# Reordering the instruction streams of four fused graph layers, with the seams ordered engine by engine

### What does this kernel compute?

```python
h = maximum(layernorm(x), 0); x = x + L0(h, adj)   # 4-head attention, masked by adj, projection, layernorm with gamma, beta
h = maximum(layernorm(x), 0); x = x + L1(h, adj)   # graph attention: softmax over m of leaky(e1[n]+e2[m]), masked; weighted sum of h@W; elu
h = maximum(layernorm(x), 0); x = x + L2(h, adj)   # per kind k of edge: leaky((h*a_k) @ h.T); the kind that adj names is chosen; sigmoid; @ h + bias
h = maximum(layernorm(x), 0); x = x + L3(h, adj)   # graph attention again, softmax over the other axis; elu
```

### What does the change do?

The arithmetic and the buffers are the same; only the order of instructions on the engines differs. Within a step, the first layer's orders change in small places on PE, DVE, ACT and POOL. The second and fourth layer share one function: DVE does the masked scores before the moments of the next batch, ACT does the peaks after two of four rises, and POOL does the update and the adjacency load before the norm. In the third layer, ACT makes the normalised rows h_new after its first gate instead of after its third, and takes in the turned rows ahead of the first scores; PE turns two tiles of codes before the first products and the last tile after the last; DVE updates x after the first choice instead of the second; POOL adds the bias before its products. At the seams `steps_in_order` has a list for each engine, and a step can be split by stage (`stages`).

```diff
-    return [Batch(t - lag) if 0 <= t - lag < BATCH else None for lag in range(lags)]
+def found_at(t, lags, stages):
+
+    return [Batch(t - lag) if 0 <= t - lag < BATCH and (stages is None or lag in stages) else None
+            for lag in range(lags)]
 
...
@@ -736,10 +737,18 @@
 
         def step(found):
             b0, b3, done = found[0], found[3], found[ELU + 1]
+            if done:
+                update(done)
+            if b0 and not last_layer:
+                if b0.n >= 2:
+                    pool.wait_ge(s["masked"], b0.n - 1)
+                else:
+                    pool.wait_ge(ahead["masked"], BATCH - 1 + b0.n)
+                pool.dma_start(adj[:, b0.par, :].rearrange("p (t m) -> p t m", m=NODES),
+                               adj_in[b0.n:b0.n + 1, :, :].rearrange("b (t p) m -> p (b t) m", p=P)
+                               ).then_inc(adj_got[b0.par], 16)
             if b0:
                 norm.on_pool(nc, pool, b0, s["xn_ready"], b0.n - 1)
-            if done:
-                update(done)
             if b0:
                 if b0.n >= 2:
...
@@ -933,30 +934,30 @@
             if b2:
                 rises(b2.n, 1)
             if b2:
-                rises(b2.n, 2)
-            if b2:
-                rises(b2.n, 3)
-            if b2:
                 peaks(b2.n)
-            if b1:
-                rectify(b1.n)
             if turn:
                 evacuate(turn.n, 0)
+            if b1:
+                rectify(b1.n)
             if last:
                 exp_of_negatives(last.n)
             if b2:
+                rises(b2.n, 2)
+            if b2:
                 exponentials(b2.n, 0)
+            if b2:
+                rises(b2.n, 3)
+            if b2:
+                exponentials(b2.n, 1)
+            if b2:
+                exponentials(b2.n, 2)
             if turn:
                 evacuate(turn.n, 2)
-            if b2:
-                exponentials(b2.n, 1)
-            if b2:
-                exponentials(b2.n, 2)
+            if b1:
+                copy_values(b1.n)
             if b2:
                 exponentials(b2.n, 3)
-            if b1:
-                copy_values(b1.n)
-        return lambda t: step(found_at(t, LAGS))
+        return lambda t, stages=None: step(found_at(t, LAGS, stages))
...
@@ -1082,13 +1083,18 @@
     s = {n: k.sem(n) for n in names.split()}
 
     def on_sp(sp):
-        return lambda t: None
+        return lambda t, stages=None: None
 
     def on_pool(pool):
         def step(found):
             b0, b1, b2, b3 = found
             if b0:
                 norm.on_pool(nc, pool, b0, s["h_new_ready"], b0.n - 1)
+            if b1:
+                pool.wait_ge(s["hT_ready"], b1.n + 1)
+                pool.wait_ge(s["hhi_ready"], b1.n + 1)
+                nc.gpsimd.tensor_tensor(hlo[:, b1.par, :], hT[:], hhi[:, b1.par, :].bitcast(F32),
+                                        ALU.subtract).then_inc(s["hlo_ready"], 1)
             if b0:
                 if b0.n >= 2:
                     pool.wait_ge(s["adjT_psum"], 4 * (b0.n - 1))
@@ -1097,11 +1103,12 @@
                 pool.dma_start(adj[:, b0.par, :].rearrange("p (t m) -> p t m", m=NODES),
                                adj_in[b0.n:b0.n + 1, :, :].rearrange("b (t p) m -> p (b t) m", p=P)
                                ).then_inc(adj_got[b0.par], 16)
-            if b1:
-                pool.wait_ge(s["hT_ready"], b1.n + 1)
-                pool.wait_ge(s["hhi_ready"], b1.n + 1)
-                nc.gpsimd.tensor_tensor(hlo[:, b1.par, :], hT[:], hhi[:, b1.par, :].bitcast(F32),
-                                        ALU.subtract).then_inc(s["hlo_ready"], 1)
+            if b2:
+                if b2.n == 0:
+                    pool.wait_ge(c["late_got"], c["late_count"])
+                pool.wait_ge(s["h_new_ready"], b2.n + 1)
+                nc.gpsimd.tensor_tensor(by_tile(x_rows(X, b2)), by_tile(x_rows(X, b2)), over_tiles(c["bias2"][:]), ALU.add
...
@@ -1159,12 +1160,12 @@
                 norm.on_dve(nc, dve, x_tiles(X, b0), b0)
             if b2:
                 choose(b2, 0)
-            if b2:
-                choose(b2, 1)
             if b3:
                 dve.wait_ge(s["pv_done"], b3.n + 1)
                 dve.wait_ge(s["bias_added"], b3.n + 1)
                 nc.vector.tensor_tensor(x_rows(X, b3), psO[:], x_rows(X, b3), ALU.add).then_inc(s["x_updated"], 1)
+            if b2:
+                choose(b2, 1)
             if b2:
...
@@ -1217,18 +1218,18 @@
 
         def step(found):
             b0, b1, b2, b3 = found
-            if b2:
-                take_first(b2, 0)
+            if b1:
+                if due(16 * (b1.n - 1)):
+                    act.wait_ge(s["score_psum"], 16 * (b1.n - 1))
+                act.wait_ge(s["hT_psum"], b1.n + 1)
+                nc.scalar.activation(hhi[:, b1.par, :], psH[:], ACT.Copy).then_inc(s["hhi_ready"], 1)
             if b1:
                 act.wait_ge(s["hT_psum"], b1.n + 1)
                 if due(4 * b1.n):
                     act.wait_ge(s["haT_ready"], 4 * b1.n)
                 nc.scalar.activation(hT[:], psH[:], ACT.Copy).then_inc(s["hT_ready"], 1)
-            if b1:
...
@@ -1236,39 +1237,39 @@
                 for kd in range(KINDS):
                     nc.scalar.activation(ahi[:, b1.par, kd, :], psH[:], ACT.Copy, scale=w["a"][:, kd:kd + 1]
                                          ).then_inc(s["ahi_ready"], 1)
+            if b2:
+                take_first(b2, 1)
             if b1:
                 codes_of(b1, 0)
-            if b1:
-                codes_of(b1, 1)
-            if b2:
-                take_first(b2, 1)
-            if b2:
-                gates(b2, 0)
             if b1:
                 if due(b1.n - 1):
                     act.wait_ge(s["pv_done"], b1.n - 1)
                 act.wait_ge(s["h_new_ready"], b1.n + 1)
                 nc.scalar.activation(h[:, b1.par, :], h_new[:], ACT.Copy).then_inc(s["h_ready"], 1)
+            if b1:
+                codes_of(b1, 1)
             if b2:
                 take_first(b2, 2)
             if b2:
-                gates(b2, 1)
-            if b1:
-                codes_of(b1, 2)
-            if b1:
-                codes_of(b1, 3)
-            if b2:
-                take_first(b2, 3)
-            if b2:
-                gates(b2, 2)
+                gates(b2, 0)
             if b0:
                 if due(b0.n):
                     act.wait_ge(s["hT_psum"], b0.n)
                     act.wait_ge(s["h_ready"], b0.n)
                 norm.apply(nc, act, h_new, x_tiles(X, b0), b0, ACT.Relu).then_inc(s["h_new_ready"], 1)
+            if b1:
+                codes_of(b1, 2)
+            if b2:
+                take_first(b2, 3)
+            if b2:
+                gates(b2, 1)
+            if b1:
+                codes_of(b1, 3)
+            if b2:
+                gates(b2, 2)
             if b2:
                 gates(b2, 3)
-        return lambda t: step(found_at(t, LAGS))
+        return lambda t, stages=None: step(found_at(t, LAGS, stages))
...
@@ -1342,12 +1343,12 @@
                     last = nc.tensor.transpose(psH[:, t * P:(t + 1) * P], h_new[:, t * DIM:(t + 1) * DIM],
                                                c["ident"])
                 last.then_inc(s["hT_psum"], 1)
+            if b1:
+                transpose_codes(b1, 0)
+            if b1:
+                transpose_codes(b1, 1)
             if b2:
                 products(b2, 0)
-            if b1:
-                transpose_codes(b1, 0)
-            if b1:
-                transpose_codes(b1, 1)
             if b3:
                 weigh(b3)
             if b2:
@@ -1356,11 +1357,11 @@
                 products(b2, 2)
             if b1:
                 transpose_codes(b1, 2)
+            if b2:
+                products(b2, 3)
             if b1:
                 transpose_codes(b1, 3)
-            if b2:
-                products(b2, 3)
-        return lambda t: step(found_at(t, LAGS))
+        return lambda t, stages=None: step(found_at(t, LAGS, stages))
...
-    seam01 = [(1, 2), (0, end + 1)] if engine == "dve" else [(0, end + 1), (1, 2)]
-    second = [(0, end + 2)] + [(1, t) for t in range(3, end)] + [(2, 0), (1, end)]
-    seam12 = [(1, end + 1), (2, 1), (1, end + 2), (1, end + 3), (2, 2), (1, end + 4), (1, end + 5)]
-    third = [(2, t) for t in range(3, end)]
-    seam23 = [(3, 0), (2, end), (3, 1), (2, end + 1)]
-    return first + seam01 + second + seam12 + third + seam23 + [(3, t) for t in range(2, end + 5)]
+    orders = {
+        "sp": (
+            [(0, t) for t in range(0, BATCH + 4)]
+            + [(3, t) for t in range(6, BATCH + 6)]
+        ),
+        "pool": (
+            [(0, t) for t in range(0, BATCH + 1)]
+            + [(1, 0), (0, BATCH + 1), (1, 1), (0, BATCH + 2), (1, 2), (0, BATCH + 3)]
+            + [(1, t) for t in range(3, BATCH + 2)]
```

(152 more changed lines are left out.)

59 lines of the change are left out of this document (19 added, 40 removed).

### Where does the old version spend its time?

One profiled execution on the slowest core, in us unless ns is written; L12 is line 12 of the kernel. 1 busy time (PEld: TensorE's weight loads), 2 busy tenths in 40 slices (PEclk: granted clock), 3 DMA queues, 4 the chain that ended last, 5 costly groups with the idle time before them and its releaser, 6 DMA issues. The chain is left out here.

```text
span 1005.4 us, 20740 instructions
## 1 busy us (share of the span) xinstructions
PE 866.2 (86%) x6118; PEld 673.1 (67%) x6148; DVE 779.1 (77%) x2348; ACT 761.9 (76%) x1685; POOL 651.6 (65%) x1012
## 2 busy tenths in 40 slices
PE   3799999999999984798886788998998998768887
PEld 1566766766666653587775666776776776657776
DVE  2688888888888874588773488798788788758884
ACT  1789999999999876799984376666666665289995
POOL 3126545656545469989975576776776775468994
PEclk9999999999999996799997899999999999969999
DMA  9778888778888412433441111221121220001112
GB/s 164 105 96 116 118 113 117 108 102 119 115 113 112 64 23 42 64 54 55 63 64 21 23 22 22 30 34 22 25 40 22 30 36 1 1 1 33 35 41 63
DMA packets 56894, 61.00 MB, mean 61 GB/s; under 512 B 3024, under 2 KB 44112, under 8 KB 56784
## 3 DMA queue, kind: packets, MB, share of 16 engines
q1 hardware_dynamic: 31440, 34.52, 23.8%
q0 software_dynamic: 25344, 25.17, 17.3%
HBM read 55.48 MB, written 4.19 MB: 59 GB/s over the span
## 5 line engine op out<-in xcount | busy, mean ns | idle before, releaser
L436 ACT ACTIVATE att_prob<-att_score,att_low 128x512 f32<-128x512 f32 x256 | 182.4, 714 | 24.7 <-DVE att_low L317 24.7
L317 DVE CUSTOM_DVE_ANT_0 att_score<-att_psS,att_away 128x512 f32<-128x512 f32 x256 | 165.2, 679 | 15.8 <-PE att_psS L510 12.2
L1146 DVE COPY_PREDICATED kinds_chosen<-kinds_is_kind,kinds_psS 128x256 f32<-128x256 uint16 x384 | 135.1, 439 | 43.7 <-PE kinds_psS L1296 41.6
L525 PE MATMUL att_psT<-all_kept,att_prob 128*128 128x128 f32 x1024 | 147.9, 277 | 5.7 <-ACT att_probT L445 4.8
L525 PEld LDWEIGHTS att_psT<-all_kept,att_prob 128*128 128x128 f32 x1024 | 115.4, 141 | 55.1 <-issue 33.2
L445 ACT ACTIVATE att_probT<-att_psT 128x512 f32<-128x512 f32 x192 | 111.0, 588 | 11.6 <-PE att_psT L525 9.2
L1294 PE MATMUL kinds_psS<-kinds_hhi,kinds_ahi 128*128 128x512 f32 x256 | 115.5, 451 | 2.6 <-DVE kinds_not_first L1178 1.7
L510 PE MATMUL att_psS<-att_ks,att_qs 96*128 96x512 f32 x256 | 94.6, 448 | 10.6 <-DMA att_ks<-att_klo 8.0
L1296 PE MATMUL kinds_psS<-kinds_hhi,kinds_alo 128*128 128x512 f32 x256 | 100.6, 393 | 0.0
L1295 PE MATMUL kinds_psS<-kinds_hlo,kinds_ahi 128*128 128x512 f32 x256 | 99.9, 390 | 0.0
L113 POOL TENSOR_SCALAR att_norm_var<-att_norm_mv 128x4 f32<-128x4 f32 x16 | 3.1, 193 | 139.0 <-DVE att_norm_mv L102 139.0
(11 more groups left out here) (135 smaller groups left out, 2186.0 us busy)
## 6 DMA issues: line engine op xcount, KB each, us to landing
all_adj<-in_adj POOLq DMA_DIRECT2D x48, 512.0 KB, 5.6
att_qs<-att_qhi SPq DMA_DIRECT2D x32, 256.0 KB, 5.0
att_ks<-att_khi SPq DMA_DIRECT2D x32, 256.0 KB, 7.2
all_x<-in_x SPq DMA_DIRECT2D x16, 256.0 KB, 9.2
att_qs<-att_qlo SPq DMA_DIRECT2D x16, 256.0 KB, 7.0
att_ks<-att_klo SPq DMA_DIRECT2D x16, 256.0 KB, 8.7
out<-all_x SPq DMA_DIRECT2D x16, 256.0 KB, 2.3
all_first<-in_first SPq DMA_DIRECT2D x1, 322.5 KB, 3.4
```

The costliest lines, as they stand in the source:

```text
L317: nc.vector.tensor_tensor_reduce(score[:, hd, :], psS[:, hd, :], away[:, b.par, nt * NODES:(nt + 1) * NODES], 1.0, FAR, ALU.add, ALU.min, ...
L436: nc.scalar.activation(prob[:, g % 2, hd, :], score[:, hd, :], ACT.Exp, bias=low[:, g % 2, hd:hd + 1], scale=-1.0, accum_out=total[:, b.pa ...
L525: last = nc.tensor.transpose(psT[:, hd % 2, mt, :], prob[:, g % 2, hd, mt * P:(mt + 1) * P], c["ident"])
L1146: nc.vector.copy_predicated(chosen[:, t % 2, halves[i]], is_kind[:, kind - 2, cols[i]], psS[kind - 1][:, halves[i]]).then_inc(s["score_tak ...
```

### How fast was the old version?

| | |
|---|---|
| median of 3 runs | 1012.1 us (1009.39 to 1014.49) |
| profiled execution, its own time | 1007.28 us |
| its span in the profile | 1005.4 us |
| busy: PE, DVE, ACT, POOL | 86%, 77%, 76%, 65% of the span |
| mean granted TensorE clock | 0.964 |

### What did the forecast say?

Limits differ by layer: PE and ACT nearly full in the first, POOL in the second, PE in the third. 15 + 10 + 3 = 28 us off 1012.1 gives 984 us, range 961 to 1009 us.

### What happened to the run time?

New time over old: 0.9742, so faster.

The changed kernel takes 985.1 us (median of three executions, 984.5 to 986.73), the kernel before 1011.13 us (median of 4). A fourth execution of the changed kernel took 2926 us and is left out of the ratio; with it the median is 985.9 us. The ratio is 0.9742, with a 95% interval of 0.9706 to 0.9778: about 26 us faster. The profiled execution took 986.73 us, with a span of 984.9 us and a mean granted clock of 0.974.

What follows compares the result with a forecast made beforehand.

Steps and rivals of the forecast that it cites:

- 15 us for the third layer: Third layer: h_new made two gates earlier removes PE's 1.4 us wait per batch, 23 us at most; two thirds counted, 15 us.
- 3 elsewhere: First layer: PE busy 97% and ACT 92%, so a new order gives perhaps 3 us; none expected from the second layer.
- The seam term: Two seams: third layer's work runs beside the second's serial elu chain with per-engine orders; 10 of some 25 idle us.
- The other side that was named: First layer's orders add 24 us of PE waits, POOL's early bias delays third layer's next batch; 1018 us, slower chance 0.11.

### Why the time was right and the terms were not

**The forecast time was met, its sum was not.** 984 us were forecast and 985.1 measured, but three terms were wrong and cancelled, so the agreement was luck. The forecast counted 15 us for the third layer, 10 for the seams and 3 elsewhere. In the traces of the kernel before and after, the seams give 27.6 us, the third layer 2.8, the steady batches of the second and fourth layer 2.4 together, and the first layer takes 11.6 more; the start and the end take 0.7 more, which makes 20.5 us between these two profiles.

**The main cause is the seams, the stretches where layers meet.** All three are shorter: 63.2 to 53.9, 52.0 to 38.7 and 22.1 to 17.1 us. Two parts of the change do this. The new lists of steps, put alone into the kernel before, gave 15.4 us (1010.2 to 994.8); with the old lists the changed kernel took 1002.1. They work at the second and third seam. At the second, DVE had stood 9.1 us before not_first (its mask of the codes) for codes that ACT had not yet copied, with the second layer's last elu operations behind it; with its step split by stage, DVE does those first. The other part is the graph attention's order within its steps: with that alone put back the changed kernel took 1001.3 us, the first seam 62.3 us again and the second 46.2. One of its waits is shown: DVE stood 6 us for the adjacency at the first seam as long as POOL issued that load last in its step. How much of the 9 us that one wait makes was not tried apart from that layer's other orders.

**The seam term was mis-sized.** The forecast counted two seams and 10 of some 25 idle us, read from three windows of 10 us. It put the lists down as the means for both. At the first seam the lists change nothing: with them alone it took 64.2 us. The gain there came from the graph attention's own order, which the forecast had called worth little because POOL sets that layer's steady period. That was right for the steady state (8.86 to 8.72 us per batch), but not for the stretch in which this pipeline fills.

**The third layer: the wait went and came back under another name.** The forecast said that h_new, the normalised rows, made early by ACT takes away 1.4 us of PE's waiting per batch, with two thirds kept. The wait for h_new did go. PE then waited 19.6 us for not_first in 275 us of this layer, where it had waited 20.3 us for h_new and 4.3 for not_first before, and fifteen batches took 280.9 instead of 283.7 us. The forecast had named not_first as the next wait, but took its duration as given. It is not: in the changed order POOL's last product runs beside it, and its median rose from 0.68 to 1.77 us. With POOL's old order not_first took 0.68 us again, yet kinds_leaky, DVE's operation before it, took 1.67 instead of 0.69, beside the bias addition, and the kernel took 987.9 us. Only with most of the bias addition left out, so that POOL was done in time, did the period fall, to 17.91 us, and the kernel to 976.5. Fifteen batches then took 269.5 us, 11.4 less than in the changed kernel. So the overlap of POOL's last operation with DVE's closing ones held back up to about 11 us (that test also spared POOL some 1.1 us of work per batch); with the 2.8 us that did come this is close to the 15 forecast.

**The first layer became slower, where a small gain was forecast.** The forecast gave 3 us to the new orders of two nearly full engines. What counted was the transfers. A batch's first score waits until the last part of k, klo, has landed, and the change puts POOL's wait for the reciprocals ahead of the adjacency load, so that this load starts 5.4 instead of 2.4 us after the first score and runs into the stacking of q and k: qhi, the high part of q, landed after 7.2 instead of 5.0 us, klo after 9.3 instead of 8.7, and PE stood 8.1 instead of 0.8 us before scores in 230 us. With POOL's old order in this layer qhi landed after 5.0 us again, fifteen batches took 324.8 instead of 330.6 us, and the kernel took 980.5 us. That explains about 5.8 of the 11.6 us. Some 3 us in the fifteen batches, and 2.7 in the last one, stay open; a new wait of DVE for ACT's khi, 19.4 us in 230 us with either order on POOL, may carry them, which was not tried.

**The other side that was named** was this layer losing 1.5 us per batch through waits of PE, and the time at 1018 us. The layer was right, and the loss about half as large, but the part of it that is explained came from a load's place and not from the score and transpose pairs; the gains at the seams were larger than it. The bias addition ahead of POOL's products, its other half, did draw out not_first, but putting it back gained nothing.

### What carries over to other kernels?

Before counting a removed wait as time, look at the operation that ends next and at what will run beside it: its duration is not a constant when another engine's work moves over it. Where layers meet, ask for each engine which instruction stands first and what stands behind it; here a step that was always done whole put a wait of 9 us in front of other work. The place of a DMA issue in an engine's order is part of the schedule of the transfers, and an issue behind an unrelated wait can collide with transfers that end on the critical path.

### What did the runs show of the hardware?

Some DVE operations are drawn out when they meet a POOL operation, and the time counts as busy: not_first took 0.68 us alone and 1.77 us when it began 0.49 us into a POOL product, and ended 0.55 us after that product; kinds_leaky took 0.69 and 1.67 us, and ended 0.55 us after the bias addition. DVE's busy time rose by 26.3 us with the same instructions. 15 of the not_first operations in the third layer account for 12.0 of it (11.3 to 23.3 us), and a small operation of the graph attention for most of the rest: gat_ntop, 32 times 128x4 numbers, rose from 8.5 to 18.2 us in all. Its median rose from 0.19 to 0.43 us. Eight times in the second layer it now lasts about 1.2 us, each time until POOL's addition to x is done. The choice of kinds on DVE, which reads one operand from PSUM, kept its 0.41 to 0.46 us in both kernels, also where POOL worked beside it: one that began at 704.85 us, inside a POOL product of 0.69 us, took 0.43.

The Trainium skill's page "SBUF — State Buffer", section "Who interferes with whom", says that DVE and GpSimd share a pair of SBUF ports, that DVE needs it in its 2-port modes or with two inputs in SBUF, and that the second to come waits for the whole of the first. The trace agrees: both drawn-out operations end just after POOL's (0.55 us).

Transfers of two queues slowed one another: with the 512 KB adjacency load on top, a 256 KB stacking transfer landed after 7.2 us instead of 5.0, and the load after 7.0 instead of 5.6.
